# Building the diagonals of B on ScalarE instead of GpSimd in a state-space attention stage

## Chip, cores and metric

One core of a Trainium2 chip runs the whole program. The metric is the device time of one execution in microseconds; three executions were timed, and one more was profiled.

## What is computed

The program is a decoder of four layers in float32 over 32 batches of 128 tokens with 128 features. The stage that is changed is the attention of layer 2, a selective state-space model with 256 inner channels (two blocks of 128) and 16 states per channel. Cut to what matters, per batch:

```
dt  = softplus(...)                      # (l, 256)
Bm, Cm = rmsnorm(...), rmsnorm(...)      # (l, 16) each
dA  = exp(dt[..., None] * A)             # decays, (l, 256, 16)
dBu = (dt * u)[..., None] * Bm[:, None, :]
h   = dA_t * h + dBu_t                   # for each step t
y   = sum over the 16 states of h * Cm
```

## The kernel before

Stages follow each other with a barrier between them; within a stage each engine has its own instruction queue, taken strictly in order, and semaphores join them. The changed stage is `l2_attn_stage` (from L1873). Its unit of work is a half batch of one channel block, numbered h = 0 to 127: for a batch b = h // 4 there are two blocks of channels and, in each, two halves of the 16 states. So a tile of a half is 128 channels by 8 states x 128 tokens. Four batches are a group g (8 groups), and a group has 16 turns s = 0 to 15, h = 16 g + s. Every engine's program runs over the same list of turns:

- TensorE: `push(h + 1)` (L1960, matmul L1969) spreads dt*u over the states. It multiplies dut, (dt*u) with tokens on the partitions, by diag, whose block n is the identity scaled row by row with state n of B. Two matmuls of 512 columns fill two banks. Ahead of a batch's first push (h % 4 == 0) it waits for `diag_made`, and ahead of each for the scan of h - 2. Then come the pieces that prepare the next group (`piece`), the output projection of the group before (`close`, L2037), and `total(h - 1)` (L1980), 8 matmuls, 16 instructions in the profile, that sum the states.
- ScalarE: a piece for the next group, then `decays(h + 2)` (L2064): 8 exps of 127 columns into one of two decay tiles. The pieces copy the convolution's input (L2074, s = 0), take Silu (L2078, L2083, s = 3), Square (L2086, s = 4), a square root (L2089, s = 5), copy dtt and ct (L2092, L2096, s = 7), add a bias (L2100, s = 8), do Exp, Identity and Ln of the softplus (L2104 to L2108, s = 9), and copy dut (L2112, s = 12).
- VectorE: `scan(h)` (L2134), the recurrence, with the decays from SBUF and the pushed products from PSUM; then `close` (L2202, L2206, L2210) and a piece (the convolution L2153 and L2155 in turns 1 and 2, the norm in 5 and 6, the softplus in 9 to 11: L2182, L2188 to L2194); then `read(h - 1)` (L2143), the product of the state with C.
- GpSimd: `diag` for batch b (L1954), one multiplication of the identity by 16 columns of xdbl, 128x2048, into one of two tiles, as soon as the pushes of batch b - 2 are done.
- SyncE: the loads of C, spread over the partitions, one per batch.

The prediction counts total(-1) as the sum of the group before's last half, push 16 as the first push of the next group.

Of the kernel before, what the change touches and what calls it, by code (L numbers as in the profile page):

```python
# [14 lines left out]
ALU = mybir.AluOpType  # L15
# [6 lines left out]
NB, T, D = 32, 128, 128  # L22
GB = 4
# [53 lines left out]
def over(ap, *shape):  # L77

    return ap.to_broadcast(list(shape))
# [1793 lines left out]
def l2_attn_stage(nc, m, a):  # L1873


    CC, NS, R = 2, 16, 64
# [5 lines left out]
    with Stage(nc, "l2a") as st:  # L1882
# [9 lines left out]
        xdbl = [st.sb(f"xdbl{i}", [128, GB, PROJ]) for i in range(2)]  # L1892
# [5 lines left out]
        diag = [st.sb(f"diag{i}", [128, NS, T]) for i in range(2)]  # L1898
# [4 lines left out]
        S = {n: st.sem(n) for n in (  # L1903
            "loaded", "cleared", "rates", "hs_made", "hs_kept", "conv_out", "u_ready", "gate_made", "gate_ready", "x_made",
            "x_squared", "mean_ready", "rooted", "x_normed", "x_turned", "dt_turned", "dtt_kept", "c_kept", "c_stored",
            "c_spread0", "c_spread1", "dt_made", "dt_biased", "dt_low", "dt_exp", "dt_one", "dt_log", "du_made", "du_turned",
            "du_kept", "diag_made", "pushed", "decays", "scanned", "read", "summed", "y_summed", "y_gated", "out_made", "added")}
        dchain = Chain(st.sem("dve_order"))
        achain = Chain(st.sem("act_order"))
        V, A_, P_, E_ = nc.vector, nc.scalar, nc.gpsimd, nc.tensor  # L1910
# [15 lines left out]
        with nc.Block() as block:  # L1926
            @block.sync
            def _(sp):
                for dst, src, how in loads:
                    s = a[src]  # L1930
                    if how:
                        s = s.rearrange(how, p=128)
                    sp.dma_start(dst[:], s).then_inc(S["loaded"], 16)
                for (c0, n), src in zip(parts, ("L2_attn_dt_ln_w", "L2_attn_b_ln_w", "L2_attn_c_ln_w")):
                    sp.dma_start(ln_w[:, c0:c0 + n], over(a[src].unsqueeze(0), 128, n)).then_inc(S["loaded"], 16)
                for b in range(NB):
                    if b % GB == 0:
                        g = b // GB
                        sp.wait_ge(S["c_kept"], g + 1)
                        sp.dma_start(c_rows[b:b + GB].rearrange("j n t -> n j t"), g4(ct[:])).then_inc(S["c_stored"], 16)  # L1940
                        sp.wait_ge(S["c_stored"], 16 * (g + 1))
                    if b >= 2:
                        sp.wait_ge(S["read"], 4 * (b - 1))
                    sp.dma_start(spread[b % 2], over(c_rows[b].rearrange("n t -> (n t)").unsqueeze(0), 128,
                                                     NS * T)).then_inc(S[f"c_spread{b % 2}"], 16)

            @block.gpsimd
            def _(pool):
                for b in range(NB):
                    g, j = b // GB, b % GB  # L1950
                    pool.wait_ge(S["x_normed"], g + 1)
                    if b >= 2:
                        pool.wait_ge(S["pushed"], 4 * (b - 1))
                    P_.tensor_tensor(diag[b % 2][:], over(m.ident[:].unsqueeze(1), 128, NS, T),  # L1954
                                     over(xdbl[g % 2][:, j, R:R + NS].unsqueeze(2), 128, NS, T),
                                     ALU.mult).then_inc(S["diag_made"], 1)

            @block.tensor
            def _(pe):
                def push(h):  # L1960
# [92 lines left out]
            @block.scalar  # L2053
            def _(act):
                def decays(h):
                    g, j, c, half = unit(h)
                    q = h // 2
                    if half == 0:
                        if q >= 2:
                            act.wait_ge(S["scanned"], 2 * (q - 1))  # L2060
                        if q % 8 == 0:
                            act.wait_ge(S["du_made"], g + 1)
                    for n in range(8 * half, 8 * half + 8):
                        ins = A_.activation(decay[q % 2][:, n, 1:T], c4(dt[g % 2][:])[:, c, j, 1:T], ACT.Exp,  # L2064
                                            scale=rate[:, c, n:n + 1])
                    ins.then_inc(S["decays"], 1)

                def piece(s, n):
                    if s == 0:
                        for c in range(CC):  # L2070
                            act.wait_ge(S["hs_made"], CC * n + c + 1)
                            if n:
                                act.wait_ge(S["conv_out"], CC * n)
                            A_.copy(cin[:, c, :, 1:1 + T], g4(ps[:, 7 - c, :])).then_inc(S["hs_kept"], 1)  # L2074
                    if s == 3:
                        for c in range(CC):
                            act.wait_ge(S["conv_out"], CC * n + c + 1)
                            A_.activation(u[n % 2][:, c], u[n % 2][:, c], ACT.Silu, bias=cb[:, c, :]).then_inc(S["u_ready"], 1)  # L2078
                        if n >= 2:
                            act.wait_ge(S["y_gated"], n - 1)  # L2080
                        for c in range(CC):
                            act.wait_ge(S["gate_made"], CC * n + c + 1)
                            A_.activation(gate[n % 2][:, c], g4(ps[:, 7 - c, :]), ACT.Silu).then_inc(S["gate_ready"], 1)  # L2083
                    if s == 4:
                        act.wait_ge(S["x_made"], n + 1)
                        A_.activation(sq[:], xp, ACT.Square).then_inc(S["x_squared"], 1)  # L2086
                    if s == 5:
                        act.wait_ge(S["mean_ready"], n + 1)
                        A_.activation(root[:], mean[:], ACT.Sqrt).then_inc(S["rooted"], 1)  # L2089
                    if s == 7:  # L2090
                        act.wait_ge(S["dt_turned"], n + 1)
                        A_.copy(dtt[:], ps[0:R, 7, :]).then_inc(S["dtt_kept"], 1)  # L2092
                        act.wait_ge(S["x_turned"], n + 1)
                        if n:
                            act.wait_ge(S["c_stored"], 16 * n)
                        A_.copy(ct[:], ps[0:NS, 6, :]).then_inc(S["c_kept"], 1)  # L2096
                    if s == 8:
                        for c in range(CC):
                            act.wait_ge(S["dt_made"], CC * n + c + 1)
                            A_.activation(dt[n % 2][:, c, :], ps[:, 6 + c, :], ACT.Identity,  # L2100
                                          bias=dtb[:, c, :]).then_inc(S["dt_biased"], 1)
                    if s == 9:
                        act.wait_ge(S["dt_low"], n + 1)
                        A_.activation(sg[:], sg[:], ACT.Exp).then_inc(S["dt_exp"], 1)  # L2104
                        act.wait_ge(S["dt_exp"], n + 1)
                        A_.activation(one[:], sg[:], ACT.Identity, bias=m.ones[:, 0:1]).then_inc(S["dt_one"], 1)
                        act.wait_ge(S["dt_one"], n + 1)
                        A_.activation(du[:], one[:], ACT.Ln).then_inc(S["dt_log"], 1)  # L2108
                    if s == 12:
                        for k in range(2):  # L2110
                            act.wait_ge(S["du_turned"], 2 * n + k + 1)
                            A_.copy(dut[n % 2][:, 2 * k:2 * k + 2, :],  # L2112
                                    ps[:, 6 + k, :].rearrange("p (j c) -> p j c", c=CH)).then_inc(S["du_kept"], 1)

                act.wait_ge(S["loaded"], LOADED)
                act.wait_ge(S["cleared"], 1)
                A_.activation(rate[:], rate[:], ACT.Exp).then_inc(S["rates"], 1)
                act.wait_ge(S["rates"], 2)
                for g, s in turns:
                    h = 16 * g + s  # L2120
                    if 0 <= g + 1 < NG:
                        piece(s, g + 1)
                    if 0 <= h + 2 < NH:
                        decays(h + 2)

            @block.vector
            def _(dve):
# [382 lines left out]
```

## Time and profile before

| | |
|---|---|
| median of three executions | 7382.02 us (7372.92 to 7383.39) |
| profiled execution | 7381.7 us, span 7379.9 us |
| changed stage, within the span | about 3995 to 4775 us |
| busy over the span: TensorE, VectorE, ScalarE, GpSimd | 78%, 48%, 31%, 13% |
| all builds of a diagonal (L1954) | 32, 119.2 us |
| exps of the decays (L2064) | 1024, 304.9 us |

A row of the timeline has the start in us from the span's start, the duration in us from the first instruction's start to the last one's end, the engine (PE is TensorE, DVE VectorE, ACT ScalarE, POOL GpSimd), the line, the operation with its output and inputs, and the number of instructions merged; in square brackets stands how long the engine was idle before and whose end it waited for. Instructions of one engine overlap by about 0.1 us, so a step's cost is best read from start to start.

### The profile page before, as it was taken

How to read it: one execution, taken by the hardware profiler on the slowest of the kernel's cores; microseconds unless marked ns; L12 is line 12 of the kernel's file. 1: busy time of each engine (PE TensorE's matmuls, PEld its weight loads, DVE VectorE, ACT ScalarE, POOL GpSimd, SP SyncE). 2: the span in 40 equal slices, each digit the busy share in tenths (PEclk: the TensorE clock that was granted, in tenths of full speed). 3: DMA queues.
4: the chain of work that ended last, by engine and by line, in shares of the span. 5: the costliest groups of instructions: out<-in, count | busy, mean ns of one | idle time of the engine just before them, and what ended most of it. 6: DMA issues, size and time to landing. Idle time of an engine off the chain costs nothing. (4 is left out here: it accounts for less than half of the span.)

```text
span 7379.9 us, 89965 instructions
## 1 busy us (share of the span) xinstructions
PE 5764.7 (78%) x36886; PEld 4397.7 (60%) x36886; DVE 3520.8 (48%) x5545; ACT 2304.0 (31%) x4160; POOL 979.7 (13%) x536
## 2 busy tenths in 40 slices
PE   5512289999999996997996777748998553996997
PEld 3312178778788775665774555536766442664775
DVE  3486445555565554442113888851125635444001
ACT  1101133333333332442333655513331112332332
POOL 0000010000000000220000111100004200220786
PEclk6556589999999996997997999859999756997998
DMA  1000111111111111000000111100000000000433
GB/s 27 0 3 0 68 37 40 41 47 41 43 40 40 40 42 43 1 1 24 1 1 16 46 46 42 40 0 24 1 1 2 1 4 4 1 1 23 55 34 51
DMA packets 283040, 178.84 MB, mean 24 GB/s; under 512 B 212611, under 2 KB 257039, under 8 KB 273042
## 3 DMA queue, kind: packets, MB, share of 16 engines
q1 hardware_dynamic: 245778, 156.43, 7.5%
q0 software_dynamic: 36864, 16.79, 2.6%
q8 instruction: 288, 4.72, 0.3%
q14 instruction: 110, 0.90, 0.0%
HBM read 130.71 MB, written 42.47 MB: 23 GB/s over the span
## 5 line engine op out<-in xcount | busy, mean ns | idle before, releaser
L765 PE MATMUL banks<-x_norm_t,l1a_taps 128*128 128x128 f32 (+3 forms) x4096 | 539.7, 287 | 50.6 <-POOL l1a_taps L733 50.6
L765 PEld LDWEIGHTS banks<-x_norm_t,l1a_taps 128*128 128x128 f32 x4096 | 493.2, 197 | 105.1 <-POOL l1a_taps L733 51.0
L1980 PE MATMUL banks<-l2a_state,ident 128*128 128x128 f32 x2048 | 289.4, 301 | 149.8 <-DVE l2a_state L2143 149.7
L1793 POOL DMA_INDIRECT expert_rows<-l3e_term,l3e_idx x256 | 396.9, 1550 | 71.1 <-issue 70.8
L1980 PEld LDWEIGHTS banks<-l2a_state,ident 128*128 128x128 f32 x2048 | 273.1, 213 | 221.7 <-DVE l2a_state L2143 203.5
L190 PE MATMUL banks<-ident,x_norm 128*128 128x128 f32 x352 | 63.2, 364 | 391.6 <-DVE x_norm L155 215.3
L2134 DVE TENSOR_TENSOR_SCAN l2a_state<-l2a_decay,banks 128x1024 f32<-128x1024 f32 x128 | 292.1, 2282 | 66.8 <-PE banks L1969 65.0
L2064 ACT ACTIVATE l2a_decay<-l2a_dt,l2a_rate 128x127 f32<-128x127 f32 x1024 | 304.9, 388 | 21.5 <-DVE l2a_state L2134 21.2
L743 POOL TENSOR_TENSOR l1a_v<-l1a_v,l1a_k_root 128x1024 f32<-128x1024 f32 x32 | 60.8, 1900 | 1773.4 <-ACT l1a_k_root L978 1773.4
L190 PEld LDWEIGHTS banks<-ident,x_norm 128*128 128x128 f32 x352 | 60.6, 197 | 394.2 <-DVE x_norm L155 217.2
L1954 POOL TENSOR_TENSOR l2a_diag<-ident,l2a_xdbl 128x2048 f32<-128x2048 f32 x32 | 119.2, 3725 | 1286.4 <-DVE l2a_xdbl L2178 690.6
L926 ACT ACTIVATE x_norm<-banks 128x512 f32<-128x512 f32 x128 | 76.4, 597 | 672.9 <-PE banks L765 672.9
L1080 DVE TENSOR_TENSOR l1a_ctmp<-l1a_cy,l1a_ca 128x126 f32<-128x126 f32 (+22 forms) x992 | 253.0, 255 | 58.1 <-DMA l1a_ca<-l1a_blocks 25.6
L1748 ACT ACTIVATE l2e_hid<-banks,l2e_b 128x512 f32<-128x512 f32 x256 | 175.8, 687 | 321.5 <-PE banks L1717 321.4
L1748 ACT ACTIVATE l1e_hid<-banks,l1e_b 128x512 f32<-128x512 f32 x256 | 175.8, 687 | 321.0 <-PE banks L1717 321.0
L1748 ACT ACTIVATE l3e_hid<-banks,l3e_b 128x512 f32<-128x512 f32 x256 | 175.6, 687 | 320.1 <-PE banks L1717 320.1
L1728 PEld LDWEIGHTS banks<-l3e_w,l3e_hid 128*128 128x128 f32 x2048 | 254.1, 192 | 30.1 <-issue 30.1
L1728 PEld LDWEIGHTS banks<-l2e_w,l2e_hid 128*128 128x128 f32 x2048 | 254.1, 192 | 30.1 <-issue 30.1
L1728 PEld LDWEIGHTS banks<-l1e_w,l1e_hid 128*128 128x128 f32 x2048 | 254.1, 192 | 30.1 <-issue 30.1
L1728 PE MATMUL banks<-l1e_w,l1e_hid 128*128 128x128 f32 x2048 | 270.4, 275 | 0.0
L1728 PE MATMUL banks<-l2e_w,l2e_hid 128*128 128x128 f32 x2048 | 270.4, 275 | 0.0
L1728 PE MATMUL banks<-l3e_w,l3e_hid 128*128 128x128 f32 x2048 | 270.4, 275 | 0.0
(638 smaller groups left out, 12685.1 us busy)
## 6 DMA issues: line engine op xcount, KB each, us to landing
l1a_decay<-l1a_decay_rows SPq DMA_DIRECT2D x32, 1024.0 KB, 4.7
x_norm<-l2a_c_rows SPq DMA_DIRECT2D x32, 1024.0 KB, 4.7
l1a_ca<-l1a_blocks SPq DMA_DIRECT2D x64, 256.0 KB, 3.8
l1a_solved<-l1a_cy SPq DMA_DIRECT2D x64, 128.0 KB, 2.6
l1a_yb<-l1a_solved SPq DMA_DIRECT2D x32, 256.0 KB, 3.3
l1a_taps<-L_attn_conv_rows SPq DMA_DIRECT2D x4, 1536.0 KB
l1a_blocks<-ctx_tok SPq DMA_DIRECT2D x64, 64.0 KB, 1.9
l1a_blocks<-ctx_feat SPq DMA_DIRECT2D x64, 64.0 KB, 1.9
```

The source lines that it names most:

```text
L190: ins = nc.tensor.transpose(m.ps[:, g, j * T:(j + 1) * T], m.xn[:, GB * g + j, :], m.ident[:])
L743: P_.tensor_tensor(heads(v[b % 2][:]), heads(v[b % 2][:]), over(k_root[b % 2][:].unsqueeze(2), 128, H1, HD1), ALU.mult).then_inc(S["v_scal ...
L765: ins = E_.matmul(out[:, c * T + late:(c + 1) * T], taps[:, 3 - late, w], m.xt[:, b * T:(b + 1) * T - late], start=(late == 0), stop=(late ...
L926: A_.activation(qk[b % 2][:, kind == "k", 4 * half:4 * half + 4, :], src.rearrange("p (c t) -> p c t", t=T), ACT.Silu).then_inc(S["item_ke ...
L1080: dchain(dve, V.tensor_tensor(part, over(cy[:, 0:nc_, s:s + 1], 128, nc_, nt), over(ca[:, s:s + 1, s + 1:32], 128, nc_, nt), ALU.mult))
L1728: E_.matmul(out, hid[n % 2][:, c, j * T:(j + 1) * T], w2s[:, e, c, :], start=(c == 0), stop=False)
L1748: A_.activation(hid[n % 2][:, c, :], ps[:, c, :], func, bias=b1s[:, e, c:c + 1]).then_inc(S["acted"], 1)
L1793: P_.indirect_dma_start(rows, bass.IndirectOffsetOnAxis(ap=idx[i][:, j:j + 1], axis=0), term[i][:, j, :], None, compute_op=ALU.add).then_i ...
L1954: P_.tensor_tensor(diag[b % 2][:], over(m.ident[:].unsqueeze(1), 128, NS, T), over(xdbl[g % 2][:, j, R:R + NS].unsqueeze(2), 128, NS, T), ...
L1980: ins = E_.matmul(ps[:, 4 + c, j * T:(j + 1) * T], m.ident[:], state[h % RING][:, k * T:(k + 1) * T], start=(half == 0 and k == 0), stop=( ...
L2064: ins = A_.activation(decay[q % 2][:, n, 1:T], c4(dt[g % 2][:])[:, c, j, 1:T], ACT.Exp, scale=rate[:, c, n:n + 1])
L2134: V.tensor_tensor_scan(state[h % RING][:], flat(decay[q % 2][:])[:, half * HT:(half + 1) * HT], ps[:, 2 * (h % 2):2 * (h % 2) + 2, :].rear ...
```

## The change

The program of GpSimd in this stage is removed. ScalarE makes the same tiles, state by state, with 16 multiplications of the identity (128x128) by a column of xdbl. It does so in three portions, behind the decays of the turns s % 4 = 0, 1 and 2, for the batch that begins at the end of these four turns; the last of them raises `diag_made`. Both waits that GpSimd had stand ahead of the first portion.

```
-            @block.gpsimd
-            def _(pool):
-                for b in range(NB):
-                    g, j = b // GB, b % GB
-                    pool.wait_ge(S["x_normed"], g + 1)
-                    if b >= 2:
-                        pool.wait_ge(S["pushed"], 4 * (b - 1))
-                    P_.tensor_tensor(diag[b % 2][:], over(m.ident[:].unsqueeze(1), 128, NS, T),
-                                     over(xdbl[g % 2][:, j, R:R + NS].unsqueeze(2), 128, NS, T),
-                                     ALU.mult).then_inc(S["diag_made"], 1)
...
+                def diagonals(b, lo, hi):
+                    if lo == 0:
+                        act.wait_ge(S["x_normed"], b // GB + 1)
+                        if b >= 2:
+                            act.wait_ge(S["pushed"], 4 * (b - 1))
+                    for n in range(lo, hi):
+                        ins = A_.mul(diag[b % 2][:, n, :], m.ident[:], xdbl[b // GB % 2][:, b % GB, R + n:R + n + 1])
+                    if hi == NS:
+                        ins.then_inc(S["diag_made"], 1)
...
                 for g, s in turns:
                     h = 16 * g + s
                     if 0 <= g + 1 < NG:
                         piece(s, g + 1)
                     if 0 <= h + 2 < NH:
                         decays(h + 2)
+                    if 0 <= h // 4 + 1 < NB and s % 4 < 3:
+                        diagonals(h // 4 + 1, *((0, 6), (6, 11), (11, NS))[s % 4])
```

## Rows read from the trace of the kernel before

**Rows 1.** Busy time of each engine in one group, with TensorE's granted clock (PEclk)
```profile
4336.15:4431.69 95.54, 74.16 (x380) 52.60 (x380) 82.19 (x61) 56.26 (x151) 14.81 (x4) 0.91 0.13 45
```

**Rows 2.** VectorE lines of the stage: duration in ns, least/median/most
```profile
L2143 DVE TENSOR_TENSOR l2a_state<-l2a_state,x_norm x128: 1190/1210/4667, 4052.7 to 4766.5; 128x1024 f32<-128x1024 f32 x128
...
L2155 DVE SCALAR_TENSOR_TENSOR l2a_u<-l2a_cin,l2a_taps,l2a_u x48: 750/752/3978, 4007.0 to 4627.4; 128x512 f32<-128x512 f32 x48
```

**Rows 3.** Timeline of VectorE: start, duration, instructions, idle before and its releaser
```profile
4045.51 4.54 DVE L2134 TENSOR_TENSOR_SCAN l2a_state<-l2a_decay,banks 128x1024 f32<-128x1024 f32 x2 [6.58 <-PE banks L1969]
...
4129.40 2.27 DVE L2134 TENSOR_TENSOR_SCAN l2a_state<-l2a_decay,banks 128x1024 f32<-128x1024 f32 x1
...
4327.53 0.75 DVE L2202 SCALAR_TENSOR_TENSOR l2a_y<-l2a_u,l2a_skip,banks 128x512 f32<-128x512 f32 x1 [1.20 <-PE banks L1980]
...
4386.49 4.46 DVE L2188 SCALAR_TENSOR_TENSOR l2a_y<-l2a_one,l2a_sg 128x1024 f32<-128x1024 f32 x1 [1.55 <-ACT l2a_du L2108]
...
4413.12 2.59 DVE L2143 TENSOR_TENSOR l2a_state<-l2a_state,x_norm 128x1024 f32<-128x1024 f32 x1
```

**Rows 4.** Timeline of ScalarE; the first row is of an earlier stage
```profile
1758.06 4.77 ACT L985 ACTIVATE l1a_e<-ident,l1a_cs 128x128 f32<-128x128 f32 x16
...
4049.90 7.10 ACT L2064 ACTIVATE l2a_decay<-l2a_dt,l2a_rate 128x127 f32<-128x127 f32 x24
...
4353.64 0.49 ACT L2086 ACTIVATE l2a_sq<-banks 128x384 f32<-128x384 f32 x1 [6.68 <-PE banks L2001]
...
4359.29 4.77 ACT L2064 ACTIVATE l2a_decay<-l2a_dt,l2a_rate 128x127 f32<-128x127 f32 x16
...
4387.77 7.10 ACT L2064 ACTIVATE l2a_decay<-l2a_dt,l2a_rate 128x127 f32<-128x127 f32 x24
...
4403.47 1.07 ACT L2112 COPY l2a_dut<-banks 128x512 f32<-128x512 f32 x2 [8.60 <-PE banks L2027]
```

**Rows 5.** Timeline of TensorE's matmuls in the stage
```profile
4041.72 5.95 PE L1969 MATMUL banks<-l2a_diag,l2a_dut 128*128 128x512 f32 x8 [0.77 <-ACT l2a_dut L2112]
...
4325.55 1.95 PE L1980 MATMUL banks<-l2a_state,ident 128*128 128x128 f32 x16
...
4342.66 3.78 PE L1980 MATMUL banks<-l2a_state,ident 128*128 128x128 f32 x16 [6.66 <-DVE l2a_state L2143]
...
4351.68 1.92 PE L2001 MATMUL banks<-l2a_w_x,l2a_u 128*128 128x96 f32 x16
...
4367.31 3.59 PE L1980 MATMUL banks<-l2a_state,ident 128*128 128x128 f32 x16 [4.89 <-DVE l2a_state L2143]
...
4370.74 1.88 PE L1969 MATMUL banks<-l2a_diag,l2a_dut 128*128 128x512 f32 x4
...
4372.46 0.60 PE L2007 MATMUL banks<-ident,l2a_xdbl 128*64 128x128 f32 x4
...
4373.33 1.95 PE L1980 MATMUL banks<-l2a_state,ident 128*128 128x128 f32 x16
...
4375.12 1.88 PE L1969 MATMUL banks<-l2a_diag,l2a_dut 128*128 128x512 f32 x4
...
4376.93 1.98 PE L2019 MATMUL banks<-l2a_dtt,l2a_w_dt 64*128 64x512 f32 x4
...
4402.83 1.04 PE L2027 MATMUL banks<-ident,l2a_du 128*128 128x128 f32 x8
```

**Rows 6.** Matmuls after short idles of TensorE, in an earlier stage
```profile
1071.24 1.13 PE L810 MATMUL banks<-x_norm 64*128 64x256 f32 x8 [3.00 <-DVE ctx_tok L1034]
...
1072.30 2.05 PE L765 MATMUL banks<-x_norm_t,l1a_taps 128*128 128x128 f32 x16
...
1768.72 1.25 PE L810 MATMUL banks<-x_norm 64*128 64x256 f32 x8 [2.69 <-DVE ctx_tok L1034]
...
1769.90 3.52 PE L765 MATMUL banks<-x_norm_t,l1a_taps 128*128 128x128 f32 x16
...
2475.20 1.17 PE L810 MATMUL banks<-x_norm 64*128 64x256 f32 x8 [2.67 <-DVE ctx_tok L1034]
```

## The prediction

> **What bounds the kernel now.** I read the stages in the order of time, and only one of them is touched: the state-space attention, from 3995 to 4775 us of the span. I then took one of its eight groups of four batches out of the timeline, with the busy time per engine in that stretch [rows 1]. A group has 16 turns (s = 0 to 15); in each, VectorE scans one half batch and multiplies the half before it by C, TensorE pushes the next half through the diagonals and sums the half before, and ScalarE makes 8 exps for two halves ahead. The group shown takes 95.54 us. VectorE is busy 82.2 us of it, TensorE 74.2, ScalarE 56.3, GpSimd 14.8 in four builds of 3.7 us. The reader is to see that no engine is full: the stretch is a ring of hand-overs in which VectorE and TensorE take turns, and ScalarE spends 39 us waiting at fixed places (before the copy of dut it waits 8.60 us, before the square 6.68 us) [rows 4].
>
> Part of VectorE's 82.2 us is no work. Its product with C takes 1.21 us in the median and up to 4.67; a convolution tap takes 0.75 and up to 3.98 [rows 2]; L2188, a product as wide as the one with C, takes 4.46 [rows 3]. Each long one begins as GpSimd's build of a diagonal (L1954) does and ends about 1.2 us after it. Per group that is 3.23 (tap, turn 2) + 3.46 (product with C, turn 6) + 3.25 (L2188, turn 10) + 1.38 (product with C near turn 14, 2.59 for 1.21 [rows 3]) = 11.3 us. A scan is never lengthened.
>
> The Trainium skill (SBUF — State Buffer, Who interferes with whom) says that a VectorE instruction with two SBUF inputs and a GpSimd instruction that reads SBUF exclude each other for the whole instruction, and the later one blocks. The trace agrees, as the four long instructions per group show, and the scan, whose second input is in PSUM, keeps its length. By that rule, taken alone, the change would give back all 11.3 us per group; that is the third rival below.
>
> **What the change does, part by part.**
>
> *GpSimd's builds go.* VectorE loses the 11.3 us per group. TensorE also gains: after the idle of 6.66 us that the stalled tap causes, its next 16 matmuls of a sum take 3.78 us instead of 1.95 [rows 5], at the lower clock.
>
> *ScalarE gets 16 multiplications per batch.* The same operation exists in another stage: 16 of ident by a column, 128x128, in 4.77 us, the first row of [rows 4]. The exps have the same pitch, 24 in 7.10 us, so 0.2925 us each with about 0.1 us more for the last. One batch costs 4.7 us, one group 18.7 us, 32 batches 150 us. ScalarE goes from 56.3 to 75 us per group. As a sum this fits into 95.5 us. The order does not let it fit: the queue waits in order, so between a wait of ScalarE and the next diag_made lie three rounds of exps (decays for h+2 at s%4 = 0, 1, 2) and the 16 multiplications: 40 instructions, 11.8 us. Push 4b stands on TensorE behind diag_made, scan 4b behind the push. What was spare ahead of each push is consumed.
>
> *One group walked along this chain.* Numbers are starts, taken from the rows; the links are those of TensorE between hand-overs.
> 1. Push 16 (the next group's first) to the sum total(1). Push to the next instruction is 1.72 us (4370.74 to 4372.46), total to the next push 1.79 (4373.33 to 4375.12). Push 1.72, total 1.79, push 1.72, the input projection L1989 1.72: total(-1) starts at 6.95. From the start of total(-1) to L2202 1.98 (4325.55 to 4327.53), and from there to total(1) 15.13 now (to 4342.66), less the 3.23 of the stall, 11.90. Sum 20.8 [rows 3, 5].
> 2. total(1) 1.8, push 4 1.72, total(2) 1.79, push 5 1.72, then L2001, and 1.96 from it to the square (4351.68 to 4353.64): 9.0 [rows 4, 5].
> 3. The square to the exps after the square root 5.65 (4353.64 to 4359.29, with 8 exps in it), 16 exps and 16 multiplications 9.4, last one's 0.1: 15.1, then push 8.
> 4. Push 8 to L2019: 6.2 (4370.74 to 4376.93).
> 5. From L2019 over the two Identity, 8 exps, Exp, Identity, Ln and their table loads to the exps after Ln 10.84 (to 4387.77), then again 9.5: 20.35, then push 12.
> 6. Push 12 1.72, total 1.79, push 13 1.72, L2027 to the copy 0.64 (4402.83 to 4403.47), over both copies 0.97 (1.07 less 0.1 of overlap): 6.8.
> 7. 24 exps and 16 multiplications 11.8, then push 16.
>
> Sum 20.8 + 9.0 + 15.1 + 6.2 + 20.35 + 6.8 + 11.8 = 90.0 us, 5.5 us under 95.5. So half of the stall is eaten by ScalarE's 40-instruction blocks at pushes 8, 12 and 16; at push 4 the diagonals are ready 3 us early. The multiplications of turn 8 also delay Exp, Identity and Ln of turn 9 by 1.8 us, and VectorE's L2188 behind them, which already waits 1.55 us for ScalarE [rows 3]; this lies inside link 5. The two waits that the first portion brings (x_normed, pushed) are met a turn earlier and cost nothing; the decays of the same turn already wait for a later event.
>
> *What it does to TensorE's clock.* On the walk TensorE is idle before total(1) 6.66 - 3.23 = 3.4 us. Before push 8: diag_made comes 2.0 + 15.1 = 17.1 us after L2001; total(5) starts 15.63 after it now (4351.68 to 4367.31), 12.2 without the stall, and ends 14.1 after it: 2.9. Before push 16: diag_made comes 13.4 after L2027, whose 0.9, three sums and two pushes fill 9.9: 3.5. Before total(9) it is about 6. Now the stalls of turns 2, 6 and 10 make three longer ones, 6.66 and 4.89 us the two in the rows [rows 5]. Nearest rows for 2.9 to 3.5: eight idles of 2.6 to 2.7 us in an earlier stage, the first at 1766 (2.69), the last at 2472 (2.67), are each followed by half speed (16 matmuls in 3.52 us against 2.05), and one of 3.00 us is not [rows 6]. I take eight in ten. A burst of low clock costs what total(1) shows now, 3.78 against 1.95, so 1.7 us to 1.8, and on the walk TensorE is on the path right after each of the three. The burst after the 6 us idle is there now too and mostly falls into ScalarE's Ln block; I give it 0.3. Per group: 3 x 0.8 x 1.7 + 0.3 = 4.4 us, giving 94.4 us, 1.1 less than now. Bounds: no burst 90.0, all of them 95.4, and with longer ones, rival two.
>
> *Start.* Now push 0 starts at 4041.72, as soon as dut is copied, since GpSimd had the first diagonals ready [rows 5]. In the changed queue 11 multiplications, a table load (1.3), 8 exps and 5 multiplications lie between the end of those copies and diag_made: 3.2 + 1.3 + 2.35 + 1.5 = 8.4. Once, +8.3 us.
>
> *First group.* It has no output of a group before, and takes 83.9 us now (scan 4045.51 to 4129.40 [rows 3]). Walked alike: the exps start 4.4 after the first scan (4049.90 [rows 4]), 40 instructions to 16.2, push 4, total 1.72 on, push 5 1.79 on, L2001 1.72 on, square 23.4, then links 3 to 7 (60.3) and 1.9 from push to scan: 85.6. Two short idles at eight in ten and the 0.3 make 88.6: +4.7.
>
> *Last group.* No pieces, ScalarE has the room; two stalled products with C, each like the one near turn 14 (1.38 us over), come back mostly: I take -2.3.
>
> **Sum.** 8.3 + 4.7 - 6 x 1.1 - 2.3 = +4.1 us. The profiled execution took 7381.7 us (span 7379.9), 0.3 under the median of 7382.02. So 7386.
>
> **Rivals.** (1) The clock holds through the idles of 3 us, as it did after the one of 3.00: groups at 90.0 to 92, so 8 + 2 - 6 x (3.5 to 5.5) - 2 = -13 to -25: 7357 to 7369. Against it are the eight idles that were shorter and still cost. (2) ScalarE's Ln block decides the wrong way: the clock is still low when push 12 comes. The place is turn 11: total(9) runs slowly after 6 us of idle, then TensorE idles 1.6 us more for diag_made. It decides from 5.2 us after total(9) starts; the slow sum in the rows lasts 3.78 us, short of it [rows 5]. If it reaches that far, push 12, total(10) and push 13 run at half speed, 1.7 to 3.4 us in each of seven groups, +12 to +24: 7398 to 7410, slower than before. (3) The whole stall comes back, because the queue of ScalarE runs ahead of where I put it: 7 x 11.3 + 2.6 = 82 us, 7300. Against: at the start of each block ScalarE waits for TensorE today, so the block cannot begin sooner, and it needs 11.8 us where 24 exps alone need 7.1. (4) TensorE takes every idle as a burst and my links lack a little: groups at 95.5 to 96.5, 7391 to 7397, still about level.
>
> **How the numbers follow.** Forecast and rival 4, groups between 93 and 96.5 us: 0.55. Rival 1: 0.21. Rival 2: 0.20. Rival 3: 0.04. 0.2% is 14.8 us, about what a measurement of this kernel tells from no change, so faster is under 7367.3 and slower over 7396.8. Faster: most of rival 1 and rival 3, 0.19. Slower: nearly all of rival 2 and the edge of the forecast, 0.27. The rest, 0.54, is level. The range cuts half of rival 1 and rival 3 below and the worst of rival 2 above: 7363 to 7408. The forecast's own range is 7374 to 7397.
>
> **What the changed profile would show.** The C product, taps and L2188 all at their short length (step 1). The multiplications at 0.29 us pitch under L2110, ScalarE at 75 us per group (step 2). Waits of push (L1969) for ScalarE at three of four batches, none before (step 3). L2188's wait growing from 1.55 us to 3 (link 5). Scan 0 some 8 us later after the copies of dut. Clock: four short low bursts per group in place of three. The prediction is wrong if pushes wait for scans rather than diagonals, or if the groups have fewer low bursts than now.

## The result, and the profile after

The changed kernel takes 7402.6 us in the median of seven runs (7396.1 to 7409.9), the kernel before 7382.0 in seven runs. The ratio is 1.003, with a 95% interval of 1.0018 to 1.0041: slower by 0.3%, or 20 us. The forecast was 7386, inside 7363 to 7408. By the prediction's own line at 7396.8 this is "slower", to which it gave 0.27; the time lies outside the forecast's own 7374 to 7397 and inside the 7398 to 7410 of rival two. The profiled execution has a span of 7400.8 us, 20.9 more than before.

Line numbers after the change: the sum is L1969 and the push L1958, the exps L2053, the multiplications L2110, the scan L2135, the product with C L2144, the taps L2156, and L2188 became L2189.

Three groups of the changed kernel, one after the other, in the columns of [rows 1]; the groups repeat in threes:
```profile
4244.02:4339.26 95.24, 75.28 (x382) 51.32 (x382) 71.20 (x61) 74.83 (x215) 0.00 (x0) 0.91 0.12 45
4339.26:4435.26 96.00, 76.03 (x382) 51.67 (x382) 71.09 (x60) 74.94 (x215) 0.00 (x0) 0.91 0.12 45
4435.26:4534.09 98.83, 78.85 (x382) 53.02 (x381) 71.09 (x60) 74.94 (x215) 0.00 (x0) 0.88 0.12 43
```
A group takes 95.2, 96.0 or 98.8 us where it took 95.54 [rows 1]. VectorE is busy 11.1 us less (71.1 for 82.2), ScalarE 18.7 us more (74.9 for 56.3). What differs among the three is not work (the counts of instructions agree within one) but how TensorE's low clock falls: the longest has a granted clock of 0.88.

The VectorE lines that were stalled, least, median and most in ns, which answer to [rows 2] and to L2188 in [rows 3]:
```profile
L2144 DVE TENSOR_TENSOR l2a_state<-l2a_state,x_norm x128: 1198/1201/1226, 4060.3 to 4787.1; 128x1024 f32<-128x1024 f32 x128
...
L2156 DVE SCALAR_TENSOR_TENSOR l2a_u<-l2a_cin,l2a_taps,l2a_u x48: 750/752/754, 4006.5 to 4646.5; 128x512 f32<-128x512 f32 x48
...
L2189 DVE SCALAR_TENSOR_TENSOR l2a_y<-l2a_one,l2a_sg x8: 1224/1226/1226, 4033.5 to 4692.0; 128x1024 f32<-128x1024 f32 x8
```
The longest of each line is now at most 0.03 us over its shortest. All the stalls are gone.

ScalarE (ACT) in the longest group, from the block that ends in the diagonals for push 8 over those for push 12 to the end of those for push 16; it answers to [rows 4]:
```profile
4478.45 1.56 ACT L2110 ACTIVATE l2a_diag<-ident,l2a_xdbl 128x128 f32<-128x128 f32 x5
4484.79 0.58 ACT L2081 COPY l2a_dtt<-banks 64x512 f32<-64x512 f32 x1 [4.79 <-PE banks L1996]
...
4494.36 1.85 ACT L2110 ACTIVATE l2a_diag<-ident,l2a_xdbl 128x128 f32<-128x128 f32 x6
...
4508.16 1.55 ACT L2110 ACTIVATE l2a_diag<-ident,l2a_xdbl 128x128 f32<-128x128 f32 x5
...
4517.64 1.07 ACT L2101 COPY l2a_dut<-banks 128x512 f32<-128x512 f32 x2 [5.59 <-PE banks L2016]
...
4528.81 1.56 ACT L2110 ACTIVATE l2a_diag<-ident,l2a_xdbl 128x128 f32<-128x128 f32 x5
```
TensorE's matmuls in the same group, in the form of [rows 5]:
```profile
4454.17 2.54 PE L1969 MATMUL banks<-l2a_state,ident 128*128 128x128 f32 x16 [3.44 <-DVE l2a_state L2144]
4456.50 3.12 PE L1958 MATMUL banks<-l2a_diag,l2a_dut 128*128 128x512 f32 x4
...
4475.15 2.05 PE L1969 MATMUL banks<-l2a_state,ident 128*128 128x128 f32 x16 [1.45 <-DVE l2a_state L2144]
4480.15 3.75 PE L1958 MATMUL banks<-l2a_diag,l2a_dut 128*128 128x512 f32 x4 [2.95 <-ACT l2a_diag L2110]
...
4504.55 3.78 PE L1969 MATMUL banks<-l2a_state,ident 128*128 128x128 f32 x16 [5.93 <-DVE l2a_state L2144]
4509.86 3.75 PE L1958 MATMUL banks<-l2a_diag,l2a_dut 128*128 128x512 f32 x4 [1.53 <-ACT l2a_diag L2110]
4513.41 2.04 PE L1969 MATMUL banks<-l2a_state,ident 128*128 128x128 f32 x16
...
4530.48 3.58 PE L1958 MATMUL banks<-l2a_diag,l2a_dut 128*128 128x512 f32 x4 [3.38 <-issue]
```
The reader is to put the two side by side. The last multiplication for push 8 ends at 4480.01, push 8 starts at 4480.15. That for push 12 ends at 4509.71, push 12 starts at 4509.86. That for push 16 ends at 4530.37, push 16 starts at 4530.48 (the profile puts this idle down to "issue"). So three of four pushes hang on ScalarE; push 4 (4456.50) follows the sum ahead of it without a gap. The idles ahead of them are 2.95, 1.53 and 3.38 us, ahead of total(1) 3.44 and ahead of total(9) 5.93. The instructions behind four of them are slow, at TensorE's low clock: pushes 8 and 16 in 3.75 and 3.58 us where a push takes 1.88, total(9) in 3.78 where a sum takes 1.95, total(1) in 2.54 with push 4 behind it in 3.12. Push 12 is slow too (3.75): it starts 5.3 us after total(9), and from there to its end TensorE is at the lower of its two levels, 1.2 and 2.4 GHz (a granted clock of 0.50, in the columns of [rows 1]):
```profile
4504.60:4513.40 8.80, 7.27 (x20) 4.93 (x21) 5.72 (x4) 7.45 (x26) 0.00 (x0) 0.50 0.00 0
```
The idle of 1.45 us is followed by a sum at full speed.

It is not so in every group. In the group of 96.0 us the idle ahead of total(1) is the same, and the sum and push 4 run at full speed:
```profile
4358.37 2.05 PE L1969 MATMUL banks<-l2a_state,ident 128*128 128x128 f32 x16 [3.44 <-DVE l2a_state L2144]
4360.26 1.88 PE L1958 MATMUL banks<-l2a_diag,l2a_dut 128*128 128x512 f32 x4
```
In the group of 95.2 us the idles are again the same, and push 12 runs at full speed (1.95 us), though it too starts 5.3 us after total(9).

The start of the stage, TensorE and VectorE, after the copies of dut:
```profile
4049.58 5.28 PE L1958 MATMUL banks<-l2a_diag,l2a_dut 128*128 128x512 f32 x8 [9.09 <-ACT l2a_diag L2110]
...
4053.18 4.46 DVE L2135 TENSOR_TENSOR_SCAN l2a_state<-l2a_decay,banks 128x1024 f32<-128x1024 f32 x2 [14.71 <-PE banks L1958]
```
The first scan starts at 4053.18, where it started at 4045.51 [rows 3].

The 20.9 us, by starts of scans: start +7.7, first group 92.1 for 83.9, +8.2; the six groups behind it 580.1 for 572.9, +7.2; the last group -2.4. That is 20.7.

### The profile page after: what moved, and what is told of

Read it like the earlier page. It is cut to its first block and busy times, and to the rows that moved or that the text cites. A ratio compares the mean times of both kernels' runs of the same rounds, so it can differ in the third digit from the quotient of the medians.

```text
span 7400.8 us, 90445 instructions
## 1 busy us (share of the span) xinstructions
PE 5786.1 (78%) x36886; PEld 4398.9 (59%) x36886; DVE 3445.8 (47%) x5545; ACT 2452.6 (33%) x4672; POOL 860.4 (12%) x504
## 5 line engine op out<-in xcount | busy, mean ns | idle before, releaser
L765 PEld LDWEIGHTS banks<-x_norm_t,l1a_taps 128*128 128x128 f32 x4096 | 500.1, 200 | 105.2 <-POOL l1a_taps L733 51.0
L1793 POOL DMA_INDIRECT expert_rows<-l3e_term,l3e_idx x256 | 396.9, 1550 | 71.1 <-issue 70.5
L1204 POOL TENSOR_TENSOR l3a_spread<-l3a_qt,l3a_hmask 128x2048 f32<-128x2048 f32 x32 | 115.4, 3608 | 2383.0 <-DVE l3a_qt L1393 2254.3
L2135 DVE TENSOR_TENSOR_SCAN l2a_state<-l2a_decay,banks 128x1024 f32<-128x1024 f32 x128 | 292.4, 2285 | 155.8 <-PE banks L1958 150.5
L1969 PEld LDWEIGHTS banks<-l2a_state,ident 128*128 128x128 f32 x2048 | 259.9, 203 | 162.4 <-DVE l2a_state L2144 131.1
L1969 PE MATMUL banks<-l2a_state,ident 128*128 128x128 f32 x2048 | 271.1, 288 | 87.0 <-DVE l2a_state L2144 87.0
L1958 PE MATMUL banks<-l2a_diag,l2a_dut 128*128 128x512 f32 x512 | 278.3, 672 | 65.5 <-ACT l2a_diag L2110 41.8
L2053 ACT ACTIVATE l2a_decay<-l2a_dt,l2a_rate 128x127 f32<-128x127 f32 x1024 | 311.0, 389 | 5.1 <-DVE l2a_state L2135 4.8
```

The lines of the kernel that those rows point to most:

```text
L765: ins = E_.matmul(out[:, c * T + late:(c + 1) * T], taps[:, 3 - late, w], m.xt[:, b * T:(b + 1) * T - late], start=(late == 0), stop=(late ...
L1204: P_.tensor_tensor(spread[n % 2][:], over(side[:, j * T:(j + 1) * T].unsqueeze(1), 128, H, T), over(hmask[:].unsqueeze(2), 128, H, T), ALU ...
L1793: P_.indirect_dma_start(rows, bass.IndirectOffsetOnAxis(ap=idx[i][:, j:j + 1], axis=0), term[i][:, j, :], None, compute_op=ALU.add).then_i ...
L1958: ins = E_.matmul(ps[:, 2 * (h % 2) + k, :], dut[g % 2][:, j, c * 128:(c + 1) * 128], flat(diag[h // 4 % 2][:])[:, half * HT + k * 512:hal ...
L1969: ins = E_.matmul(ps[:, 4 + c, j * T:(j + 1) * T], m.ident[:], state[h % RING][:, k * T:(k + 1) * T], start=(half == 0 and k == 0), stop=( ...
L2135: V.tensor_tensor_scan(state[h % RING][:], flat(decay[q % 2][:])[:, half * HT:(half + 1) * HT], ps[:, 2 * (h % 2):2 * (h % 2) + 2, :].rear ...
```

## The experiments

All are written against the changed kernel unless it is said otherwise. Ratios are to the kernel before, measured beside each run (its medians lie between 7382.0 and 7386.5 us). Times of groups are from start to start of scans in the profiled execution, one for each kernel. Three dots mark cuts in the code.

**How much the freed VectorE is worth.** Only the first two diagonals are built:

```
-                    for n in range(lo, hi):
+                    for n in range(lo, hi if b < 2 else lo):
...
-                        pe.wait_ge(S["diag_made"], h // 4 + 1)
+                        pe.wait_ge(S["diag_made"], min(h // 4 + 1, 2))
...
```

> The changed kernel with the diagonals built for the first two batches alone and used for all 32 (the values of the other 30 batches are left out). GpSimd stays free and ScalarE has only its exps and pieces. It measures what taking GpSimd's builds away gives by itself. Theory (the change frees VectorE of 11.3 us per group and pays it back through ScalarE's blocks): groups at 84 to 88 us, 50 to 75 us under the kernel before, 7305 to 7330 us. Rival (VectorE's stalls were mostly cover for TensorE, so little comes back even without any build on ScalarE): within 15 us of the kernel before, 7367 to 7397 us.

Measured 7297.9 us, ratio 0.9885 (0.987 to 0.990), 86 us under the kernel before, more than the theory's 50 to 75. The six groups behind the first take 82.6 to 84.3 us. VectorE's stalls were 11.3 us per group; 12 come back. The rest fits TensorE's clock, which rises in a group from 0.91 to 0.94, but no run takes it apart. The rival is refuted.

**ScalarE's work with nobody waiting for it.** The kernel before, plus:

```
+                    for n in range(lo, hi):
+                        ins = A_.mul(spare[:, n, :], m.ident[:], xdbl[b // GB % 2][:, b % GB, R + n:R + n + 1])
```

> The kernel before, with GpSimd's builds as they are, and ScalarE doing the same 16 multiplications per batch in the same three portions, but into a spare tile for which nobody waits. Theory (what costs is that the push waits for the last portion, and the portion ahead of Exp and Ln in turn 9): only turn 9 is 1.8 us later and a few exps come late, 7395 to 7410 us. Rival (ScalarE's 150 us of work as such are the cost, whoever waits for the tile): the full difference of about 75 us between the first run and the changed kernel comes on top, 7440 to 7460 us.

Measured 7388.3 us, ratio 1.0003 (0.9994 to 1.0013): no difference that can be told, by the interval at most 10 us, and less than the theory gave. The rival is refuted. A group of it, in the columns of [rows 1]:
```profile
4433.55:4529.13 95.58, 74.20 (x380) 52.64 (x380) 80.34 (x61) 74.95 (x216) 14.81 (x4) 0.91 0.12 45
```
ScalarE is busy 75 us, as in the changed kernel, and the group takes 95.6 us, as in the kernel before. The theory's 1.8 us in turn 9 do not show in the group, because L2188 (here L2203) was held up by GpSimd there anyway:
```profile
4501.74 2.70 DVE L2203 SCALAR_TENSOR_TENSOR l2a_y<-l2a_one,l2a_sg 128x1024 f32<-128x1024 f32 x1 [3.32 <-ACT l2a_du L2109]
```
It waits 3.32 us for ScalarE in place of 1.55 and takes 2.70 us in place of 4.46 [rows 3], so the later start came out of the stall. In the six groups behind the first, ScalarE's work adds 1.2 us in all (574.2 us for 572.9). The work is not free at the start of the stage, where ScalarE has no wait to spare. The first scan waits there for exps that stand behind multiplications:
```profile
4052.72 2.29 DVE L2149 TENSOR_TENSOR_SCAN l2a_state<-l2a_decay,banks 128x1024 f32<-128x1024 f32 x1 [9.71 <-ACT l2a_decay L2065]
```
It comes 3.1 us later after the transposes of du than in the kernel before, the second scan waits another 1.50 us for exps, and the first group takes 93.4 us for 83.9, with more low clock in it. But the execution that was profiled is the longest of the ten (7399.5 us), so how much of this the others have is open.

**Where in ScalarE's queue.** First all 16 in one portion, still behind decays:

```
-                    if 0 <= h // 4 + 1 < NB and s % 4 < 3:
-                        diagonals(h // 4 + 1, *((0, 6), (6, 11), (11, NS))[s % 4])
+                    if 0 <= h // 4 + 1 < NB and s % 4 == 0:
+                        diagonals(h // 4 + 1, 0, NS)
```

> The changed kernel with all 16 multiplications behind the decays of the turns s % 4 = 0, in place of 6, 5 and 5. diag_made comes 24 instructions (7.1 us) after a hand-over in place of 40 (11.8 us). Theory (pushes 8, 12 and 16 wait for diag_made): the pushes 8 and 16 no longer wait, the idles of about 3 us there and the low clock behind them go, but Ln of turn 9 is 2.9 us later: groups at 91 to 94 us, 7365 to 7390 us, 10 to 35 under the changed kernel. Rival (the exps are what is late, whichever way the multiplications are cut): scans wait for the decays of h + 3 instead, 7400 to 7415 us.

Measured 7377.4 us, ratio 0.9993 (0.9984 to 1.0002), 25 us under the changed kernel. The time is in the theory's range, but the groups behind the first take 93.4 to 96.5 us in place of 91 to 94. Pushes 8 and 16 no longer wait for the diagonals, but the idles of about 3 us do not go, because there the rival's mechanism comes true. Here it is at scan 15, the last of its group:
```profile
4508.58 7.09 ACT L2053 ACTIVATE l2a_decay<-l2a_dt,l2a_rate 128x127 f32<-128x127 f32 x24
...
4511.10 2.29 DVE L2135 TENSOR_TENSOR_SCAN l2a_state<-l2a_decay,banks 128x1024 f32<-128x1024 f32 x1 [3.15 <-issue]
...
4514.56 2.05 PE L1969 MATMUL banks<-l2a_state,ident 128*128 128x128 f32 x16 [2.78 <-DVE l2a_state L2144]
```
The exps start at 4508.58, as soon as the 16 multiplications are done, and the first 8 of them, 2.4 us, are the decays that scan 15 needs: it starts at 4511.10, 3.15 us after VectorE's instruction before, and TensorE is idle for 2.78 us behind it. Scan 7 is held up in the same way. So theory and rival are both right in part: one portion frees the pushes and delays two scans of a group. The price that the theory named is in VectorE's row of turn 10:
```profile
4486.10 1.23 DVE L2189 SCALAR_TENSOR_TENSOR l2a_y<-l2a_one,l2a_sg 128x1024 f32<-128x1024 f32 x1 [6.22 <-ACT l2a_du L2097]
```
The wait for Ln is 6.22 us; in the changed kernel it is 3.31, in the kernel before 1.55 [rows 3]. So 2.9 us more, as foreseen.

Then the same portion ahead of the pieces, in the turns whose piece has ScalarE waiting:

```
+                    if s in (0, 4, 7, 12):
+                        b = (h + 1) // 4 + 1
+                        if 0 <= b < NB:
+                            diagonals(b, 0, NS)
                     if 0 <= g + 1 < NG:
                         piece(s, g + 1)
```

> The changed kernel with the same 16 multiplications of a batch in one portion, placed ahead of the piece in turns 0, 4, 7 and 12, where ScalarE waits 6.6, 6.7, 9.0 and 8.6 us in the kernel before, in place of behind the decays. The work is the same, only its place in ScalarE's queue moves. Theory (it is the order of the queue that costs, not the amount of work): the 4.7 us vanish in waits that are there anyway, groups at 85 to 89 us as in the first run, 7315 to 7345 us. Rival (ScalarE at 75 us of some 90 per group is the bound): within 15 us of the changed kernel, 7388 to 7418 us.

Measured 7297.9 us, ratio 0.9884 (0.9869 to 0.9899): 105 us under the changed kernel with the same instructions on the same engines, and 17 under the theory's range. The rival is refuted. One portion in place of three is worth 25 of the 105, by the run before; the other 80 are the place. One group of it, and one of the first experiment, which builds nothing:
```profile
4372.24:4455.26 83.02, 72.67 (x382) 51.17 (x381) 71.10 (x61) 74.85 (x217) 0.00 (x0) 0.94 0.14 52
```
```profile
4372.14:4455.15 83.01, 72.65 (x382) 51.15 (x381) 71.10 (x60) 56.27 (x151) 0.00 (x0) 0.94 0.13 52
```
83.02 and 83.01 us, with ScalarE busy 74.9 and 56.3, and the whole kernel takes 7297.9 us in both. The work costs nothing that can be told. ScalarE's rows of that group show where it went:
```profile
4395.35 4.77 ACT L2110 ACTIVATE l2a_diag<-ident,l2a_xdbl 128x128 f32<-128x128 f32 x16
4401.85 0.49 ACT L2075 ACTIVATE l2a_sq<-banks 128x384 f32<-128x384 f32 x1 [1.74 <-PE banks L1990]
...
4412.18 4.77 ACT L2110 ACTIVATE l2a_diag<-ident,l2a_xdbl 128x128 f32<-128x128 f32 x16
4416.85 0.56 ACT L2081 COPY l2a_dtt<-banks 64x512 f32<-64x512 f32 x1
...
4438.01 4.78 ACT L2110 ACTIVATE l2a_diag<-ident,l2a_xdbl 128x128 f32<-128x128 f32 x16
4444.05 1.07 ACT L2101 COPY l2a_dut<-banks 128x512 f32<-128x512 f32 x2 [1.26 <-PE banks L2016]
```
The wait of the square is 1.74 us in place of 6.68, that of the copy of dut 1.26 in place of 8.60 [rows 4], and the copy of dtt (L2081) starts at once.

**One block alone.** Only the batch around Ln is moved, ahead of the piece of turn 7:

```
+                    if s == 7 and 0 <= g < NG:
+                        diagonals((h + 1) // 4 + 1, 0, NS)
...
-                    if 0 <= h // 4 + 1 < NB and s % 4 < 3:
+                    if 0 <= h // 4 + 1 < NB and s % 4 < 3 and s // 4 != 2:
```

> The changed kernel with one batch in four moved: the 16 multiplications of the portions of turns 8, 9 and 10 stand together ahead of the piece of turn 7; the other three batches keep their portions behind the decays. Theory (link 5, the block around Ln, is one of three separate costs): scan 8 to scan 12 takes 24 to 25 us in place of 28.6 on average, the rest stays, 7365 to 7385 us. Rival (what is gained there is lost at push 16, since the blocks are one chain): 7395 to 7405 us.

Measured 7362.6 us, ratio 0.9967 (0.9956 to 0.9979), 40 us under the changed kernel, 2 under the range. Scan 8 to scan 12 takes 23.5 to 24.5 us; five of the six groups behind the first take 90.1 to 90.8. Over the seven groups this quarter takes 33 us less than in the changed kernel, the quarter ahead of it 6 less (161.0 us for 166.7), and nothing is lost at push 16. So the rival is refuted: the block around Ln is a cost by itself, some 40 of the 105 us.

**TensorE's clock.** Extra matmuls, ident by ctx_feat into the bank that the next push overwrites, in the idles:

```
+    WARM, WARM_T = {8: 3, 0: 3}, {1: 3, 9: 6}
...
+                def fill(h, n):
+                    for k in range(n):
+                        E_.matmul(ps[:, 2 * (h % 2) + k % 2, :], m.ident[:], m.ctxt[:, 0:512], start=True, stop=True)
...
+                    if h and h % 16 in WARM:
+                        fill(h, WARM[h % 16])
...
+                    if g < NG - 1 and h % 16 in WARM_T:
+                        pe.wait_ge(S["scanned"], h + 2)
+                        fill(h + 3, WARM_T[h % 16])
```

> The changed kernel with extra matmuls of 512 columns (ident by ctx_feat, into the bank that the next push overwrites) in the idles of TensorE: 3 ahead of the wait for diag_made at pushes 8 and 16, 3 ahead of total(1), 6 ahead of total(9). Three are 2.6 us, 6 are 5.2, each a little shorter than the idle it fills. Theory (bursts of low clock behind these idles are on the path and cost 1.7 us each, 96.7 us per group against 90.0 on the walk without any): groups at 90 to 92.5 us and less than 5 us of low clock in each, 7355 to 7375 us. Rival (ScalarE sets the pace and the clock costs nothing): low clock gone, groups still 96 to 97 us, 7395 to 7410 us.

Measured 7369.0 us, ratio 0.9982 (0.9972 to 0.9991), 34 us under the changed kernel though TensorE does more. A group of it:
```profile
4421.25:4513.49 92.24, 83.56 (x412) 54.31 (x411) 71.10 (x61) 74.83 (x216) 0.00 (x0) 0.98 0.13 47
```
The granted clock is 0.98, and the six groups behind the first take 92.2 us each. One short burst of low clock is left per group, behind push 12, whose idle was not filled:
```profile
4491.08 2.75 PE L1965 MATMUL banks<-l2a_diag,l2a_dut 128*128 128x512 f32 x4 [3.26 <-ACT l2a_diag L2120]
```
Without it the group would be at some 90.5 us, an estimate from the 1.7 us that a burst costs, near the 90.0 of the walk. The rival is refuted: the low clock stands on the path.

> The version with the multiplications ahead of the pieces, with extra matmuls in its two long idles of TensorE per group: 3 ahead of total(1) (idle 3.4 us) and 4 ahead of total(9) (idle 4.2 us). Theory: the 9.3 us of low clock per group go, which gives 1.7 to 3.4 us per group, 7274 to 7288 us. Rival (the low clock of this version falls where VectorE sets the pace, or the extra matmuls delay the sums by what they save): 7292 to 7302 us.

This is the same, 3 and 4 matmuls, in the version with the portions ahead of the pieces. Measured 7293.9 us, ratio 0.9875 (0.9859 to 0.9892), 4 us less, and not told apart from that version by the intervals. Two of its groups:
```profile
4371.26:4453.85 82.59, 76.15 (x396) 51.71 (x395) 71.01 (x60) 74.84 (x217) 0.00 (x0) 0.98 0.14 52
4453.85:4534.83 80.98, 74.53 (x396) 50.08 (x395) 71.02 (x61) 74.86 (x217) 0.00 (x0) 1.00 0.15 53
```
At full clock throughout a group takes 81.0 us, 2 under the version without. The theory's 7274 to 7288 was too good, and the time lies in the rival's range: every second group still has a burst, and the six groups behind the first take 491.0 us for 500.1.

**What of GpSimd blocks VectorE.** The version ahead of the pieces, with GpSimd at work beside it on a spare tile:

```
+                    P_.tensor_tensor(spare[:], over(m.ident[:].unsqueeze(1), 128, NS, T),
+                                     over(m.ones[:, 0:NS].unsqueeze(2), 128, NS, T), ALU.mult).then_inc(S["spared"], 1)
```

> The version with the multiplications ahead of the pieces, with GpSimd again multiplying ident by 16 columns, 128x2048 and 3.6 us, once per batch as in the kernel before, but with ones and into a spare tile for which nobody waits. Theory (GpSimd's reads of SBUF block VectorE's instructions with two inputs from SBUF, whoever needs the result): the stalls of about 3.3 us return at turns 2, 6 and 10, groups at 94 to 96 us, 7370 to 7395 us. Rival (the kernel before lost its time by waiting for the diagonals as such): 7293 to 7305 us.

Measured 7385.4 us, ratio 0.9999 (0.9990 to 1.0009): all of the gain is gone. The six groups behind the first take 573.0 us, as in the kernel before (572.9), where the version without GpSimd takes 500.1.

In place of the multiplication, `P_.memset(spare[:], 1.0)`:

> The run with GpSimd at work beside the version with the multiplications ahead of the pieces, but GpSimd fills the spare tile with a constant (128x2048, it writes SBUF and reads nothing) in place of multiplying. Theory (it is GpSimd's reading that excludes VectorE's second input): no stall of VectorE, 7292 to 7305 us. Rival (any instruction of GpSimd on SBUF blocks VectorE): stalls as long as the fill, 7330 to 7390 us.

Measured 7302.2 us, ratio 0.9885 (0.9869 to 0.9902), the ratio of the version without GpSimd. GpSimd and VectorE's product with C, mean ns of one, reading run first, then writing run:
```profile
L1955 POOL TENSOR_TENSOR l2a_spare<-ident,ones 128x2048 f32<-128x2048 f32 x30 | 112.6, 3755 | 624.5 <-PE banks L1969 624.5
...
L2157 DVE TENSOR_TENSOR l2a_state<-l2a_state,x_norm 128x1024 f32<-128x1024 f32 x128 | 189.0, 1476 | 0.5
```
```profile
L1955 POOL MEMSET l2a_spare<- 128x2048 f32 x30 | 54.2, 1806 | 603.4 <-PE banks L1968 603.4
...
L2156 DVE TENSOR_TENSOR l2a_state<-l2a_state,x_norm 128x1024 f32<-128x1024 f32 x125 | 151.1, 1209 | 0.5
```
Beside the multiplications the product takes 1476 ns in the mean, beside the fills 1209. The fill is shorter (1.8 us for 3.8), so one could think that it only misses VectorE's instructions. It does not: it starts just ahead of the same ones, and they keep their length. Two pairs, of turns 6 and 10:
```profile
4413.02 1.81 POOL L1955 MEMSET l2a_spare<- 128x2048 f32 x1 [21.11 <-PE banks L1968]
4413.07 1.22 DVE L2156 TENSOR_TENSOR l2a_state<-l2a_state,x_norm 128x1024 f32<-128x1024 f32 x1
4431.73 1.80 POOL L1955 MEMSET l2a_spare<- 128x2048 f32 x1 [16.90 <-PE banks L1968]
4431.98 1.23 DVE L2201 SCALAR_TENSOR_TENSOR l2a_y<-l2a_one,l2a_sg 128x1024 f32<-128x1024 f32 x1 [1.56 <-ACT l2a_du L2107]
```
L2201 is L2188 of the kernel before, which took 4.46 us there [rows 3]. The multiplication both reads and writes SBUF, the fill only writes it.

**The start alone.** Only the first batch is built ahead of the copies of dut:

```
+                    if h == -4:
+                        diagonals(0, 0, NS)
...
-                    if 0 <= h // 4 + 1 < NB and s % 4 < 3:
+                    if 0 < h // 4 + 1 < NB and s % 4 < 3:
```

> The changed kernel with only the first batch's 16 multiplications moved, ahead of the copies of dut in turn 12 of the first preparation, where ScalarE waited 6.2 us in the kernel before; all other batches keep their portions. Theory (the start costs 7.7 us once, apart from everything else): the first scan starts 7 to 11 us earlier and the rest follows unchanged, 7390 to 7398 us. Rival (the ring takes the shift up again): 7400 to 7406 us.

Measured 7403.1 us, ratio 1.0023 (1.0013 to 1.0033): nothing, and the rival's range is met. The rows are those of the start of the changed kernel above:
```profile
4044.80 6.09 PE L1958 MATMUL banks<-l2a_diag,l2a_dut 128*128 128x512 f32 x8 [0.77 <-ACT l2a_dut L2101]
...
4048.59 4.62 DVE L2137 TENSOR_TENSOR_SCAN l2a_state<-l2a_decay,banks 128x1024 f32<-128x1024 f32 x2 [6.58 <-PE banks L1958]
```
Push 0 no longer waits for ScalarE's diagonals, and the first scan starts 4.6 us sooner (8.1 us sooner after the transposes of du, which came 3.5 us later in this execution). But the first two groups take 93.6 and 98.7 us for 92.1 and 98.8, and the third 98.9 for 95.2: the bursts of low clock fall otherwise. Here a shift at the start is not a term that stays.

## Why the prediction was right, and where it was not

*The stall* was right and came back whole (step 1): VectorE is busy 71.1 us per group in place of 82.2, and the kernel gains 86 us when nothing takes its place.

*ScalarE's cost* was right: 0.29 us each, 18.7 us per group. That order and not amount decides is shown by the move ahead of the pieces, which costs nothing that can be told.

*The walk* was right in its idles: foreseen 3.4, 2.9, 3.5, 1.6 and about 6 us, measured 3.44, 2.95, 3.38, 1.53 and 5.93. L2188's wait was to grow to 3 us and is 3.31. Its 90.0 us without low clock agree with the 92.2 of the filled kernel, where one burst is left.

*The clock* is the mis-sized term. The prediction allowed 4.4 us per group; measured are 96.7 - 90.0 = 6.7. The walk's links give 22.6, 22.3, 26.6 and 18.6 us for the four quarters of a group, from push 0 over pushes 4, 8 and 12 to push 16; by the starts of the scans they take 23.9, 23.7, 28.7 and 20.4 in the mean of six groups. The first, second and fourth hold the three idles of about 3 us: 4.5 us over the walk, for the 4.1 foreseen. One of nine such idles is followed by full speed, for the two in ten assumed. The third holds the Ln block: 2.1 us over, for the 0.3 foreseen. So most of the miss is this 0.3. Only in one group of three does the burst behind the 6 us idle fall into ScalarE's Ln block, as foreseen, and scan 8 to scan 12 takes 26.7 us; in the two others it lasts until push 12, and they take 29.6 and 29.7. That is rival two's mechanism, which the prediction argued against with a slow sum of 3.78 us, short of the 5.2 us. It comes in five of the seven groups, at some 3 us each where rival two said 1.7 to 3.4, and with it comes rival two's time. The six groups were to give back 6.7 us and cost 7.2.

*The start and the first group* were put at +8.3 and +4.7 and are +7.7 and +8.2. Most of the 3.5 us too few are the same mistake, in the first group, where scan 8 to scan 12 takes 29.1 us. That the start's +7.7 is a cost of its own, as the sum has it, the run with the first batch early does not bear out: it takes 4.6 us of it away, and the groups take as much back. *The last group* was -2.3 and is -2.4.

Together +20.7 for +4.1: forecast level, measured 0.3% slower. That it lies within the range is owed to the room that the range left for rival two, not to the sum. The third rival, the whole stall back, was not what this change does, but it is what the same instructions do in another place of the queue.

## What to carry to other kernels

Work that is handed to an engine with an in-order queue and waits to spare (here ScalarE waits 39 us of a group of 95.5) costs by its place more than by its length. Put ahead of an instruction that waits anyway, 150 us of ScalarE's time cost nothing that can be told; put behind it, in three portions and ahead of a semaphore that others need, they cost 105 us. So list where the receiving engine waits, and put the work right there, as soon as its inputs are ready. And when an idle of TensorE appears in such a plan, count the slow instructions behind it too, ask how far the low clock reaches, and fill the idle or move it. Filling gave 34 us in the changed kernel, and 4 us, which the intervals do not tell from none, in the version ahead of the pieces.

## What the runs showed of the hardware

VectorE's instructions with two inputs from SBUF were blocked by GpSimd's multiplication, which reads SBUF, and not by its fill, which only writes it. One multiplication per batch beside the stage costs 87 us, one fill of the same tile none that can be told. The Trainium skill (SBUF — State Buffer, Who interferes with whom) says that a VectorE instruction with two SBUF inputs contends with a GpSimd instruction that reads SBUF, "not with one that only writes it"; the two runs agree, with product lengths of 1476 and 1209 ns.

In the changed kernel the idles of TensorE of 2.95 and 3.38 us were each followed by instructions that ran at half speed for a part or the whole, the one of 3.44 us in two groups of three, those of 1.30 and 1.45 us in none. The low clock is no constant tax: the same work takes 95.2, 96.0 or 98.8 us per group, in turn, and a change of some microseconds elsewhere can vanish in it, as the run with the first batch early shows.
